# Normalising the first entry in three pieces, and one weight split moved to GpSimd, in a two-layer graph attention kernel

## What was changed

For the first entry of both projections the statistics are finished in pieces of two, two and four tiles, and the orders of VectorE, ScalarE and TensorE around them change with it. Layer 1 now splits the weights in the same places as layer 0 instead of all three first. The third transpose of normalised rows moves behind the first value product, and five instead of six transposes of attention output come first in layer 1. The low part of the keys' weights is made by GpSimd: in layer 0 before it issues the loads of the second entry's rows, in layer 1 after them and before its stores of the first entry's rows.

```diff
+        FIRST = ((0, 2), (2, 4), (4, NT))
+        def tiles_of(e, piece):
+            return range(*FIRST[piece]) if e == 0 else range(NT)
+        def pieces_to(e, piece):
+            return piece + 1 if e == 0 else len(FIRST) + e
...
+            def keys_weights_low():
+                pool.wait_ge(w_high_ready, 3)
+                nc.gpsimd.tensor_tensor(w_parts[:, 1, 1], w[:, 1], w_parts[:, 0, 1].bitcast(F32), ALU.subtract).then_inc(k_low_ready, 1)
...
                 for k in range(3):
                     pool.wait_ge(shared.w_loaded[k], 16)
+                keys_weights_low()
                 for i in range(PIECES):
                     load_x(1, i)
...
             else:
                 for i in range(PIECES):
                     load_x(1, i)
+                keys_weights_low()
...
+            if layer == 1:
+                weights_high(2)
+            deviation(0, 0)
             if layer == 0:
-                deviation(0, 0)
                 weights_high(2)
-                relu_high(0, 0)
-                relu_high(0, 1)
-                weights_high(0)
-                relu_high(0, 2)
-                relu_high(0, 3)
-                weights_high(1)
-            else:
-                for k in V_FIRST:
-                    weights_high(k)
-                deviation(0, 0)
-                for t in range(NT // 2):
-                    relu_high(0, t)
+            relu_high(0, 0)
             deviation(0, 1)
+            relu_high(0, 1)
+            weights_high(0)
+            relu_high(0, 2)
+            relu_high(0, 3)
+            weights_high(1)
+            deviation(0, 2)
...
-            for t in range(NT // 2):
-                look(0, t)
+            look(0, 0)
+            look(0, 1)
             variance(0, 0)
+            look(0, 2)
             invert(0, 0)
             normalise(0, 0)
             normalise(0, 1)
             weights_low(0)
             relu_low(0, 0)
+            look(0, 3)
+            variance(0, 1)
+            relu_low(0, 1)
+            invert(0, 1)
             normalise(0, 2)
-            relu_low(0, 1)
-            look(0, 4)
+            dve.wait_ge(v_bias_loaded, 16)
+            v_ready(0, 0)
             normalise(0, 3)
             relu_low(0, 2)
+            look(0, 4)
             look(0, 5)
-            dve.wait_ge(v_bias_loaded, 16)
-            v_ready(0, 0)
+            v_ready(0, 1)
+            relu_low(0, 3)
             look(0, 6)
-            relu_low(0, 3)
-            v_ready(0, 1)
             look(0, 7)
-            variance(0, 1)
-            invert(0, 1)
+            variance(0, 2)
+            invert(0, 2)
...
             v_ready(0, 7)
-            weights_low(2)
...
-                for t in range(6):
+                for t in range(5):
                     turn_att(0, t)
-            for t in range(3):
+            for t in range(2):
                 turn_h(0, t)
             for t in range(NT):
                 multiply_v(0, t)
-                if layer == 1 and t + 6 < NT:
-                    turn_att(0, t + 6)
-
-                if t == 0:
-                    turn_h(0, 3)
-                elif t >= 2 and t + 2 < NT:
+                if layer == 1 and t + 5 < NT:
+                    turn_att(0, t + 5)
+
+                if t + 2 < NT:
                     turn_h(0, t + 2)
```

More of the change, by code:

```diff
@@ L251, in project @@
         w_low_ready = m.sem("w_low_ready")
+        k_low_ready = m.sem("k_low_ready")
         h_high_ready = m.sem("h_high_ready")
@@ L327, in _ @@
                 if e == 1:
-                    sp.wait_ge(w_low_ready, 3)
+                    sp.wait_ge(w_low_ready, 2)
+                    sp.wait_ge(k_low_ready, 1)
                     for i in range(2):
@@ L425, in _, with deviation @@
         def _(act):
-            def deviation(e, half=None):
-                tiles = slice(0, NT) if half is None else slice(half * NT // 2, (half + 1) * NT // 2)
-                act.wait_ge(var_ready, half + 1 if e == 0 else e + 2)
+            def deviation(e, piece=None):
+                tiles = slice(tiles_of(e, piece)[0], tiles_of(e, piece)[-1] + 1)
+                act.wait_ge(var_ready, pieces_to(e, piece))
                 nc.scalar.activation(std[:, tiles], var[:, tiles], ACT.Sqrt).then_inc(std_ready, 1)
@@ L495, in look, with variance @@
                 nc.vector.bn_stats(stats[:, t], x[:, t]).then_inc(stats_done, 1)
-            def variance(e, half=None):
-                tiles = range(NT) if half is None else range(half * NT // 2, (half + 1) * NT // 2)
+            def variance(e, piece=None):
+                tiles = tiles_of(e, piece)
                 for t in tiles:
@@ L503, in variance, with invert @@
                 nc.vector.tensor_scalar(var[:, tiles[0]:tiles[-1] + 1], moments[:, tiles[0]:tiles[-1] + 1, 1], EPS, None, ALU.add).then_inc(var_ready, 1)
-            def invert(e, half=None):
-                tiles = slice(0, NT) if half is None else slice(half * NT // 2, (half + 1) * NT // 2)
-                n = half + 1 if e == 0 else e + 2
+            def invert(e, piece=None):
+                tiles = slice(tiles_of(e, piece)[0], tiles_of(e, piece)[-1] + 1)
+                n = pieces_to(e, piece)
                 dve.wait_ge(std_ready, n)
@@ L643, in multiply_qk @@
                 pe.wait_ge(unit_ready, units_to(e, slot))
-                if e == 0 and u % (2 * KD) == 0:
-                    pe.wait_ge(w_low_ready, 2 + tensor)
+                if e == 0 and u == 0:
+                    pe.wait_ge(w_low_ready, 2)
+                if e == 0 and u == 2 * KD:
+                    pe.wait_ge(k_low_ready, 1)
                 if u < 2:
```

## What the kernel has to compute

```python
def layernorm(x):                       # over the 384 columns
    return (x - mean(x)) / sqrt(var(x) + 1e-5)

h = maximum(layernorm(x), 0)
q, k, v = h @ Wq0 + bq0, h @ Wk0 + bk0, h @ Wv0 + bv0          # (8, 1024, 384)
s = q @ k.T / sqrt(32) + beta * adj                            # per head
x = x + softmax(where(adj > 0, s, -9e15)) @ v

h = maximum(layernorm(x), 0)
q, k, v = h @ Wq1.T, h @ Wk1.T, h @ Wv1.T + bv1
x = x + (softmax(q @ k.T * 384**-0.5 + adj) @ v) @ Wo1.T + bo1
```

## The kernel as it stood

| what | value |
|---|---|
| profiled execution | 3655.77 us |
| its span in the trace | 3654.0 us |
| TensorE busy | 3612.0 us (99%) |
| VectorE busy | 3151.0 us (86%) |
| ScalarE busy | 2926.3 us (80%) |
| GpSimd busy | 802.8 us (22%) |
| TensorE busy, 0 to 10 us | 1.04 us |
| TensorE busy, 10 to 20 us | 8.44 us of 10 |
| TensorE busy, 20 to 25 us | 4.59 us of 5 |
| TensorE busy, 25 to 300 us | all of it |
| TensorE busy, 1760 to 1780 us (layer 1 begins) | 15.00 us of 20, granted clock 0.66 |
| TensorE busy, 1780 to 1800 us | 18.74 us of 20 |
| DMA share, 1790 to 1830 us | 0.87 of the 16 engines' time |
| GpSimd issues the first store of layer 1's rows | at 1766.99 us |

### Its profile

One profiled execution on the slowest core, in us unless ns is written; L12 is line 12 of the kernel. 1 busy time (PEld: TensorE's weight loads), 2 busy tenths in 40 slices (PEclk: granted clock), 3 DMA queues, 4 the chain that ended last, 5 costly groups with the idle time before them and its releaser, 6 DMA issues. The chain is left out here.

```text
span 3654.0 us, 86830 instructions
## 1 busy us (share of the span) xinstructions
PE 3612.0 (99%) x31685; PEld 2867.5 (78%) x31685; DVE 3151.0 (86%) x5865; ACT 2926.3 (80%) x5373; POOL 802.8 (22%) x406
## 2 busy tenths in 40 slices
PE   8999999999999999999899999999999999999999
PEld 7887777777777777777788877777777777777779
DVE  7666999999999999999766589999999999999976
ACT  3224999999999999999422279999999999999972
POOL 2223435353626261710222100000000000000017
PEclk9999999999999999999999999999999999999999
DMA  7865535353534343434588654434343434343429
GB/s 259 272 240 195 152 92 152 89 153 95 149 100 145 101 145 105 136 107 125 200 323 318 256 156 129 139 111 140 109 137 112 135 107 136 109 141 100 144 80 334
DMA packets 338631, 569.01 MB, mean 156 GB/s; under 512 B 60448, under 2 KB 244512, under 8 KB 338208
## 3 DMA queue, kind: packets, MB, share of 16 engines
q1 hardware_dynamic: 324768, 517.74, 45.4%
q0 software_dynamic: 13440, 45.62, 3.8%
HBM read 386.21 MB, written 176.94 MB: 154 GB/s over the span
## 5 line engine op out<-in xcount | busy, mean ns | idle before, releaser
L923 DVE CUSTOM_DVE_ANT_0 rows_attend<-s_ps_attend,bias_shared 128x1024 f32<-128x1024 f32 x1536 | 1842.0, 1218 | 53.4 <-PE s_ps_attend L1007 3.2
L882 ACT ACTIVATE rows_attend<-rows_attend,neg_max_attend 128x1024 f32<-128x1024 f32 x1536 | 1784.8, 1162 | 2.1 <-DVE neg_max_attend L923 2.1
L1020 PEld LDWEIGHTS t_ps_attend<-ident_shared,rows_attend 128*128 128x128 f32 x12288 | 1402.3, 141 | 323.1 <-ACT rows_attend L882 162.3
L1020 PE MATMUL t_ps_attend<-ident_shared,rows_attend 128*128 128x128 f32 x12288 | 1615.1, 274 | 4.6 <-ACT rows_attend L882 2.0
L769 ACT COPY probs_attend<-t_ps_attend 128x512 f32<-128x512 f32 x1920 | 1119.5, 583 | 123.3 <-PE t_ps_attend L1020 122.4
L1007 PE MATMUL s_ps_attend<-k_st_shared,q_st_shared 128*128 128x512 f32 x3072 | 1087.2, 435 | 6.1 <-PEq L203 3.3
L769 DVE COPY probs_attend<-t_ps_attend 128x512 f32<-128x512 f32 x1152 | 792.2, 688 | 133.6 <-PE t_ps_attend L1020 133.1
L1034 PE MATMUL o_ps_attend<-probs_attend,v_attend 128*32 128x256 f32 x12288 | 742.2, 382 | 1.9 <-DVE probs_attend L769 1.9
L1034 PEld LDWEIGHTS o_ps_attend<-probs_attend,v_attend 128*32 128x32 f32 x12288 | 361.0, 109 | 336.8 <-issue 139.4
L1007 PEld LDWEIGHTS s_ps_attend<-k_st_shared,q_st_shared 128*128 128x128 f32 x3072 | 464.0, 191 | 8.7 <-issue 6.8
L637 PE MATMUL unit_ps_project<-h_t_project,w_parts_project 128*128 128x512 f32 x1728 | 429.3, 398 | 0.0
(11 more groups left out here) (64 smaller groups left out, 1399.7 us busy)
## 6 DMA issues: line engine op xcount, KB each, us to landing
q_st_shared<-q_parts SPq DMA_DIRECT2D x768, 128.0 KB, 3.1
k_st_shared<-k_parts SPq DMA_DIRECT2D x768, 128.0 KB, 2.8
bias_shared<-in_adj SPq DMA_DIRECT2D x128, 512.0 KB, 6.7
q_parts<-bias_shared SPq DMA_DIRECT2D x24, 1024.0 KB, 4.1
k_parts<-bias_shared SPq DMA_DIRECT2D x24, 1024.0 KB, 4.7
v_attend<-v_rows SPq DMA_DIRECT2D x48, 512.0 KB, 3.9
attended_t<-out_t_attend SPq DMA_DIRECT2D x192, 128.0 KB, 1.7
q_parts<-k_st_shared SPq DMA_DIRECT2D x24, 1024.0 KB, 4.5
```

The lines of the kernel that those rows point to most:

```text
L882: nc.scalar.activation(rows[:, n % 4], rows[:, n % 4], ACT.Exp, bias=neg_max[:, n // TILES % 2, t:t + 1], scale=-1.0, accum_out=row_sums[: ...
L923: nc.vector.tensor_tensor_reduce(out=rows[:, n % 4], in0=s_ps[:, n % 2], in1=shared.bias_of(layer, b)[:, q], scale=-1.0, scalar=BIG, op0=A ...
L1020: last = nc.tensor.transpose(t_ps[:, (2 * n + half) % T_BANKS, k * P:(k + 1) * P], rows[:, n % 4, half * HALF + k * P:half * HALF + (k + 1 ...
```

## Timing with the edit

The kernel needs nearly the same time, 0.26% more.

The kernel took 3668.47 us (median of 12 runs, 3662.75 to 3670.72) where the kernel before took 3658.69 us in the same rounds. The ratio is 1.0026, with a 95% interval of 1.0018 to 1.0034: slower by 9.8 us, where 3659.0 us was forecast. The profiled executions lie further apart, 3655.77 and 3669.99 us, with spans of 3654.0 and 3668.2 us, so what is read from these two traces adds up to 14.2 us and not to 9.8 us.

The account below looks back on a forecast made before the run. TensorE was taken to bound both projections once their first entries run, so only the beginnings could pay: 3659.05 - 0.5 (layer 0) + 0.6 (layer 1), about 3659 us; likeliest 3659.0 us, range 3654.5 to 3663.0.

Parts of the forecast that it names:

- The weights on GpSimd cost nothing, since nobody reads them yet: Keys' low weights, layer 0: 1.35 us off VectorE gains 0; GpSimd needs about 2.7 us, before anything reads them.
- GpSimd's stores and loads of layer 1 come later, still before they are wanted: GpSimd's row transfers: layer 0 loads some 6 us later, layer 1 stores some 16 us later, still before they are wanted.
- the strongest way to the other side: Layer 1: late stores and loads delay query and key stores; TensorE waits some 8 us, 3667 us; 0.04 for over 0.2% slower.
- The waits were summed as if a wait cost only its length: Both projections' beginnings: layer 0's -0.5 us and layer 1's +0.6 us were added to 3659.05 us.
- The first product comes 1.9 us earlier, the fifth transpose only 0.2 to 0.8 us: Layer 0's first entry: first value product 1.9 us before 12.00 us, fifth transpose 0.2 to 0.8 us earlier; -0.5 us.
- The two looks fewer: Layer 0: two looks fewer ahead of the first variance, half of 1.94 us, put at about 0.9 us.
- 0 to 1.2 us later: Layer 1's first entry: VectorE stalls again, so the fifth transpose comes 0 to 1.2 us later; +0.6 us.

## Afterwards

### Why the prediction was wrong

It forecast 3659.0 us, no change, and the kernel took 3668.47 us. The main cause is the GpSimd instruction that makes the low part of the keys' weights, at the place where the new order puts it: with that instruction's work given back to VectorE and everything else of the change kept, the kernel took 3659.71 us, 1.0005 of the kernel before against 1.0026. In layer 0 it held a VectorE instruction on which the transpose of the fifth tile of rows hangs, in layer 1 it made GpSimd's transfers late, and behind the longer waits TensorE's clock fell.

- **The weights on GpSimd cost nothing, since nobody reads them yet: wrong, this step failed.** Nobody waited for the result, but VectorE waited for the instruction. In layer 0 GpSimd's 2.61 us overlap the last variance, which took 2.03 us instead of 0.17 us and ended with it. That moved the fifth tile, the very row of work that the start of the stage hangs on. It happened wherever the two met: 0.27 us for the last variance of layer 1 in the changed kernel, 0.68 and 1.12 us for variances of layers 0 and 1 with only this instruction moved and the old halves kept, and 3.62 us instead of 1.35 us for the queries' weights when GpSimd worked later. Each time the held variance ended 0.02 to 0.04 us behind GpSimd's instruction. The Trainium skill, on its page "SBUF — State Buffer", section "Who interferes with whom", states a rule for this: the two engines share a pair of ports; a VectorE instruction with two SBUF inputs contends with a GpSimd instruction that reads SBUF, and where VectorE works in a mode that takes the shared pair besides its own, the one of the two that came first keeps the other out until it has ended. The traces agree: GpSimd's instruction had started first each time, and VectorE's instructions that read PSUM or took statistics kept their 0.54 to 0.56 us beside it.
- **GpSimd's stores and loads of layer 1 come later, still before they are wanted: wrong.** In the new order ScalarE makes the keys' high weights only after four tiles of rows, so GpSimd got to its first store 18.2 us into the stage instead of 3.7 us. The transfers fell into the stretch that was already 0.87 busy, a store of queries came late, ScalarE waited 6.59 us for its buffer, and the second entry's deviation and rows stood behind it: TensorE waited 3.94 us. With the instruction behind these transfers the wait was 1.26 us, and from the first product for the queries to the attention layer 1 took 329.3 us instead of 333.3 us. The forecast took TensorE to be the only limit once the first entry runs. It wasn't in layer 1: before the change ScalarE already waited 3.86 us for this buffer and TensorE 1.21 us. I had named this mechanism as the strongest way to the other side, at 3667 us, and gave it too little weight. That the time came out near 3667 us is luck: the mechanism cost 4 us and not the 8 us put down for it, and the rest came from layer 0 and the clock.
- **The waits were summed as if a wait cost only its length: wrong.** TensorE's clock fell behind the long ones. In layer 0 the wait grew from 1.00 to 3.85 us, and the nine products behind it took 3.07 us instead of 1.81 us at a granted clock of 0.66 over 20 to 25 us. With 15 products whose results are thrown away put into that wait, and into the one of 3.44 us in layer 1, the product took 1.83 us, the granted clock was 1.00, and the kernel took 3662.24 us (ratio 1.0010). The Trainium skill, "TensorE: Matmul & The Clock Gate", section "What's actually happening", says that the clock is either full or half, by how busy TensorE has been of late. The traces agree: inside the slow product, from 22.4 to 23.6 us, the granted clock was 0.50, and with the extra products it was 1.00 in the same stretch.
- **The first product comes 1.9 us earlier, the fifth transpose only 0.2 to 0.8 us: right for the pieces alone.** The two looks fewer were put at 0.9 us, where half of 1.94 us is 1.0 us; nothing hangs on that. The first product came at 10.09 instead of 12.00 us, and with the weights on VectorE the fifth transpose came at 20.01 instead of 20.41 us. In layer 1 it stood 19.17 us into the stage against 19.15 us before, where 0 to 1.2 us later was forecast. So the early products only turned into a longer wait, 1.98 us and 3.34 us, for the tile whose statistics weren't ready any sooner. Behind the wait in layer 1 the clock fell in that trace too, and the queries' products began 2.6 us later in the stage than before the change, which the forecast didn't have. The two parts cost more together than apart: with GpSimd's part alone the kernel took 3659.20 us (ratio 1.0004); its waits were 1.51 us and 1.26 us, the clock held behind them, and GpSimd's transfers in layer 1 began 6.3 us into the stage instead of 18.2 us.

How the difference between the changed kernel and the one with the weights on VectorE splits in the two traces (3668.2 and 3658.8 us): 3.1 us before the queries' products of layer 0 (1.7 us up to the fifth transpose, where the held variance is, and 1.5 us behind it, where the clock had fallen), 4.2 us in the second projection, all but 0.2 us behind the start of its queries' products, and 2 us behind it, where clock and stage changes differ from execution to execution. That last part is not traced to the change.

### What to carry to other kernels

Before an instruction is moved to GpSimd because its result has time, look at what VectorE does in those microseconds and at what stands behind it in GpSimd's own queue: here a GpSimd instruction of 2.6 us held a 0.17 us instruction on the critical path, and where it had to wait for its input, it kept GpSimd's transfers back by over 14 us. Bringing the first of a row of products forward is worth nothing if a later one hangs on another engine; it lengthens the wait in the middle, and a longer wait can cost more than its length by the clock. When two harmless-looking parts are joined, time them apart as well as together.

### What the runs showed of the hardware

- Waits of TensorE for the fifth transpose of 3.34 to 3.44 us in layer 1 went either way: the clock fell behind them in the changed kernel (3.44 us, transposes of 0.90 us) and with the weights on VectorE (3.34 us), and held when only layer 1's GpSimd instruction was moved (3.34 us, transposes of 0.55 us) and when only layer 0's was (3.41 us, 0.55 us). That last kernel has the changed kernel's layer 1, and its queries' products began 28.5 us into the stage instead of 31.3 us: 2.6 us of this difference of one and the same code arise behind the fifth transpose, where the clock fell in one trace and held in the other. The 3.85, 3.94 and 4.27 us waits were all followed by slow instructions, those of 1.98 and 2.27 us by none. The spread of the changed kernel's runs fits this: the nine from 3667.34 us up had a mean granted clock of 0.993 or 0.994, the three below 3665 us 0.995 or 0.996. I haven't shown that these waits are its cause.
- The change from projection to attention in layer 0 also takes two forms, which sums of waits don't foresee. The kernel before waited 1.60 us there and kept its clock; the changed one, and the one with the weights on VectorE, waited 2.8 us, and their products soon ran slow. The rows are the timelines of the kernel before and of the changed one:

```profile
337.99 1.17 PE L1007 MATMUL s_ps_attend<-k_st_shared,q_st_shared 128*128 128x512 f32 x4 [1.60 <-PEq L203]
...
340.25 0.70 PE L1007 MATMUL s_ps_attend<-k_st_shared,q_st_shared 128*128 128x512 f32 x2 [1.10 <-DVE neg_max_attend L923]
```

```profile
341.95 1.65 PE L1024 MATMUL s_ps_attend<-k_st_shared,q_st_shared 128*128 128x512 f32 x4 [2.79 <-PEq L203]
...
344.31 2.27 PE L1024 MATMUL s_ps_attend<-k_st_shared,q_st_shared 128*128 128x512 f32 x4 [0.71 <-DVE neg_max_attend L940]
```

Four products in 2.27 us ran at a fallen clock (two took 0.70 us before). Since it also stands in the trace of the kernel that took 3659.71 us, it isn't what sets the changed kernel apart from that one; why the change of stage took 1.2 us more wasn't tried. Where the attention of layer 1 begins, the waits were nearly alike in all eight traces (1.65 to 1.69 us, then 1.06 or 1.07 us), yet the four products behind ran slow in five of them and at full clock in three, the kernel before among these. So the length of the last waits doesn't tell alone whether the clock falls.
